# Expert weight splits of ScalarE and GpSimd, moved half a step later in the attention loop

## The chip, the cores and the metric

The kernel runs on one core of one Trainium2 chip: TensorE (PE) for matmuls, VectorE (DVE), ScalarE (ACT), GpSimd (POOL), and SyncE (SP), which here only issues DMAs. Each engine works through its own queue of instructions in order, and semaphores tie the queues together. The metric is the device time of one execution, in microseconds; lower is better.

## The reference, cut to what matters

16 samples, each of an image and 128 text rows of 192 numbers. The image becomes 16 tokens (five shifted copies, layer norm, a product). Then, over 144 rows a sample:

```python
h = concat([tok(x), txt], axis=1)                 # 16 x 144 x 192
h = h + attn(layernorm(h))                        # 12 heads of 16
h = h + ffn(layernorm(h))                         # 8 experts, top 2 of each row
# ffn: probs = softmax(x @ router_w.T); weights, sel = top_k(probs, 2)
#      y = gelu(x @ w1[e]) @ w2[e] for the chosen e; out[row] += weight * y
```

w1 is 8 x 192 x 768 and w2 is 8 x 768 x 192, in float32.

## The kernel before, in words

All is written out by hand: one queue an engine, the order of the Python code is the order of the queue, and each wait names a semaphore and a count. There are three stages: the image tokens (to about 57 us), the attention loop (57 to 262 us), and the experts (the rest).

**The attention loop** has eight steps, k = 0 to 7 (STEPS is 8), each with two samples. The first step and the last are written out, steps 1 to 6 run in a hardware loop of three rounds with two steps each. A step has two halves. In its first half the second sample of the step (n = 2k + 1) has its scores computed, in its second half the first sample of the next step (n = 2k + 2). A half goes like this. TensorE computes the scores (`scores`, line 560; `image_scores`, line 570). VectorE takes maxima over them (`maxima`, line 1248). TensorE turns the negated maxima (`minus_max`, lines 577 and 580). ScalarE copies them out (`aux`, line 958). TensorE computes the scores again, transposed and with the maxima taken off (`scores_t`, line 591; `image_scores_t`, line 601). ScalarE takes exponentials (`exps`, lines 967 and 969). In the next half TensorE weighs the values with them (`weighted`, lines 622 and 624), and VectorE normalises (`normalise`, line 1270 its first part). In between, TensorE projects the next step's queries and keys, one `chunk` (line 550) at a time: ScalarE evicts it (`half`, lines 949 and 952) and VectorE makes the low part of it (`low`, lines 1236 and 1238).

**The routing** of the two samples of step k - 1 goes through step k beside this: statistics, normalised rows (`post_rows`, line 1306 and on), their transposes, the router's logits. In the second half VectorE takes the top two (`route`, parts 0 to 4), ScalarE an exponential (`post_exp`, line 990), VectorE the denominators and gates (parts 5 to 7, lines 1349 to 1354), then `post_pos`: line 1362 computes each row's place and raises dv_place, lines 1365 and 1367 go on with it, and line 1369 writes the positions and raises dv_pos. TensorE's chunk 2 waits for dv_place, since it writes the bank that line 1362 reads. GpSimd waits for dv_pos and writes the rows to their experts' regions of memory with four indirect DMAs (`scatter`, line 1717).

**The expert weights** come in during the loop, expert k in step k, in four parts (PARTS): 0 and 1 are w1 in two pieces of 768 columns, 2 and 3 are w2, with 768 and 384 columns. SyncE loads them into `stage` (`weights`, lines 407 to 414). ScalarE copies each as float16 (`split_high`, line 997, raises ac_split); GpSimd subtracts that copy from the stage and keeps the rest as a second float16 (`split_low`, line 1726, raises po_split). The stage has three slots. Part 3 uses part 0's slot, so its load waits until part 0 has been subtracted (po_split at 4k + 1), and the next expert's loads wait until part 3 has been (po_split at 4k). Behind each expert's loads SyncE stores the finished rows of an earlier step (`residual_rows`).

**The handover.** Behind the loop SyncE loads the first slots of rows (line 441), TensorE transposes them (line 791) and multiplies them with the experts' weights (`up`, line 806; `down`, line 821). GpSimd first makes a small table of what is loaded (`few`), which SyncE waits for. Semaphores at which two engines' orders meet: ac_exp, pe_ST, pe_PV (exponentials, transposed scores, weighted values), pe_A (the turned maxima, raised by line 580).

## Time and profile before

| what | value |
|---|---|
| median of 3 runs | 479.16 us (469.34 to 481.75) |
| the profiled execution | 470.6 us, of which 468.8 us are the span |
| TensorE matmul busy | 383.4 us, 82% of the span |
| TensorE weight load busy | 308.4 us, 66% |
| VectorE busy | 265.9 us, 57% |
| ScalarE busy | 213.8 us, 46% |
| GpSimd busy | 212.2 us, 45% |
| mean granted TensorE clock | 0.902 of 2.4 GHz |

The profile is of one execution. A row of a timeline has the start and the duration in microseconds, the engine, the line, the operation, what it writes and reads, and how many instructions were put together; in brackets, how long the engine had stood idle, and whose semaphore ended that. "Remote" means that the semaphore rose at a time at which no instruction of the program ended. PEclk is the granted TensorE clock as a share of full speed: 1.00 is 2.4 GHz, 0.50 is 1.2 GHz, and anything between is a mean over both. The first sample's scores start at 57 us, step 1 at 87.8, step 2 at 109.6, step 3 at 135.5, and the last step at 239.7.

### The profile page before, as it was taken

Reading aid. Unit: us, or ns where it says so; the run is one execution under the profiler, and the core shown is the slowest. Engines: PE = TensorE matmul, PEld = TensorE weight load, DVE = VectorE, ACT = ScalarE, POOL = GpSimd, SP = SyncE. Lnnn points to the kernel's source line nnn. Section 1 sums busy time; section 2 is a strip of 40 time slices with the busy share of each in tenths; the row PEclk is TensorE's granted clock in tenths of the full one; section 3 lists DMA queues with packets and bytes.
Section 4 is the critical chain, followed back from the end, with each engine's and each line's share of the span. In section 5 each row is a group of like instructions: output and inputs, shape, how many; then the busy total and the mean of one; then the engine's idle time right before and its main releaser. Section 6 shows DMA issues by size and latency. Waiting matters only on the chain.

```text
span 468.8 us, 13794 instructions
## 1 busy us (share of the span) xinstructions
PE 383.4 (82%) x4727; PEld 308.4 (66%) x4727; DVE 265.9 (57%) x827; ACT 213.8 (46%) x460; POOL 212.2 (45%) x305
## 2 busy tenths in 40 slices
PE   1896599898987989697987687268999999999791
PEld 1794366665765657474655675157989898998671
DVE  3897447685775867666765392083544455344330
ACT  4333355564554646463544273065454345444330
POOL 4762014245445454546447456323354355444522
PEclk9998779999797979898897797769999999999987
DMA  8943001314132040504141213342434443343321
GB/s 237 244 112 101 2 1 52 103 36 138 36 84 86 22 147 0 169 0 135 34 122 48 71 61 69 114 101 36 54 61 62 67 55 61 61 60 50 47 35 17
DMA packets 29325, 35.04 MB, mean 75 GB/s; under 512 B 3603, under 2 KB 25540, under 8 KB 29284
## 3 DMA queue, kind: packets, MB, share of 16 engines
q1 hardware_dynamic: 20355, 25.52, 19.6%
q0 software_dynamic: 8352, 8.14, 11.7%
q10 hardware_dynamic: 576, 0.80, 0.5%
q8 instruction: 30, 0.49, 0.4%
q14 instruction: 12, 0.09, 0.1%
HBM read 22.54 MB, written 11.91 MB: 73 GB/s over the span
## 4 chain that ended last, share of the span: by engine, by line
PE 56%; DVE 13%; issue 9%; DMA 6%; ACT 5%; POOL 4%; another core or an unknown queue 4%; SPq 1%; ACTq 1%; POOLq 1%; DVEq 0%
PE bank L806 14%; PE bank L821 13%; PE bank L550 6%; PE bank L591 4%; PE bank L636 3%; PE bank L622 3%; PE bank L624 2%; DMA stage<-a_w 2%; PE bank L601 2%; PE bank L612 2%; DMA out<-xt,area 2%; PE bank L791 2%; DVE w1s L1193 1%; DMA w1s<-a_tok_mask 1%
## 5 line engine op out<-in xcount | busy, mean ns | idle before, releaser
L1826 POOL DMA_INDIRECT out<-xt,area x46 | 72.1, 1568 | 99.2 <-DVE xt L1483 61.5
L806 PE MATMUL bank<-area,w1s 128*128 128x256 f16 (+1 forms) x750 | 86.9, 275 | 15.8 <-ACT area L1081 15.1
L806 PEld LDWEIGHTS bank<-area,w1s 128*128 x750 | 71.6, 102 | 26.7 <-issue 16.6
L1074 ACT ACTIVATE area<-bank 128x512 f16<-128x512 f32 (+1 forms) x75 | 42.3, 564 | 94.9 <-PE bank L806 75.8
L821 PE MATMUL bank<-w2s,area 128*128 x828 | 74.1, 247 | 2.0 <-issue 1.3
L821 PEld LDWEIGHTS bank<-w2s,area 128*128 128x128 f16 x828 | 66.2, 98 | 6.0 <-issue 3.2
L1465 DVE TENSOR_TENSOR area<-area 128x512 f16<-128x512 f32 (+1 forms) x75 | 46.3, 643 | 40.6 <-ACT area L1075 35.9
L550 PE MATMUL bank<-xt,wqk 128*128 (+1 forms) x255 | 46.7, 325 | 0.8 <-DVE xt L1223 0.8
L967 ACT ACTIVATE area<-bank 128x432 f32<-128x432 f32 x64 | 32.2, 532 | 27.4 <-PE bank L591 21.8
L1717 POOL DMA_INDIRECT routed_rows<-area x36 | 35.9, 996 | 18.1 <-DVE area L1369 9.3
L591 PE MATMUL bank<-area 32*128 32x144 f16 x384 | 26.2, 252 | 19.5 <-ACT area L958 13.9
L1075 ACT ACTIVATE area<-bank 128x512 f32<-128x512 f32 (+1 forms) x75 | 42.0, 561 | 0.0
L1248 DVE TENSOR_REDUCE area<-bank 128x3 f16<-128x432 f32 x64 | 35.8, 602 | 3.7 <-PE bank L560 3.6
L1702 POOL COPY area<-xt 128x128 f16 (+1 forms) x48 | 13.7, 324 | 48.9 <-PE bank L612 45.0
L591 PEld LDWEIGHTS bank<-area 32*128 32x128 f16 x384 | 16.5, 105 | 28.1 <-ACT area L958 14.3
L1726 POOL TENSOR_TENSOR w2s<-stage,w2s 128x768 f32 (+3 forms) x16 | 20.4, 1280 | 30.8 <-ACT w2s L997 30.8
L1726 POOL TENSOR_TENSOR w1s<-stage,w1s 128x768 f32 (+1 forms) x16 | 26.2, 1638 | 17.3 <-ACT w1s L997 17.3
L550 PEld LDWEIGHTS bank<-xt,wqk 128*128 128x128 f16 x255 | 24.2, 108 | 12.3 <-issue 2.5
L1483 DVE TENSOR_SCALAR xt<-bank,area 128x192 f32<-128x192 f32 x38 | 14.3, 414 | 26.7 <-PE bank L821 26.7
L636 PE MATMUL bank<-wp,area 128*128 128x192 f32 x108 | 25.3, 377 | 2.2 <-DVE area L1236 2.2
L1270 DVE STREAM_TRANSPOSE area<-bank 128x448 f32<-128x448 f32 x16 | 10.4, 649 | 24.8 <-remote 19.3
L1629 POOL TENSOR_TENSOR rs<-ve,nhalf 128x2 f32<-128x2 f32 (+1 forms) x13 | 11.4, 881 | 27.1 <-DVE ve L1297 12.5
(241 smaller groups left out, 699.3 us busy)
## 6 DMA issues: line engine op xcount, KB each, us to landing
stage<-a_w SPq DMA_DIRECT2D x16, 384.0 KB
stage<-a_w SPq DMA_DIRECT2D x24, 192.0 KB, 2.5
area<-routed_rows SPq DMA_DIRECT2D x21, 196.0 KB
w2s<-a_tok_w SPq DMA_DIRECT2D x3, 720.0 KB, 13.8
h<-a_txt SPq DMA_DIRECT2D x2, 768.0 KB, 14.9
out<-h SPq DMA_DIRECT2D x8, 192.0 KB
routed_rows<-area SPq DMA_DIRECT2D x5, 196.0 KB, 3.3
w1s<-a_halo SPq DMA_DIRECT2D x1, 972.0 KB, 4.8
```

Of the source, the lines that this page charges most:

```text
L550: last = mm(bank[first_bank(i, c)][:, 0:2 * S], wqk[:, k, c, :], xt[:, t, cols], start=n == 0, stop=n == 4)
L591: last = mm(bank[2 + c][:, S * j:S * j + S], key, amax[u][r, :] if k == 2 else qs[par][r, j, u, :], start=k == 0, stop=k == 2)
L636: last = mm(bank[u][:, 0:D], src(j), wp[:, j, :], start=j == 0, stop=j == HJ - 1)
L806: last = mm(o, w, xe[q][:, t, 0:rows], start=n == 0, stop=n == 4)
L821: last = mm(bank[7][:, D * h:D * h + D], g[q][:, at:at + P], w, start=f == 0 and k == 0 and g is gh, stop=f == FC - 1 and k == 1)
L1074: actf(chunks_of(gh[q], b, rows), src, ACT.Gelu_apprx_tanh)
L1075: actf(chunks_of(g32[b], 0, rows), src, ACT.Gelu_apprx_tanh).then_inc(ac_g, 1)
L1248: last = v.tensor_reduce(mmax[u][:, c, 0:HJ], by_j(2 + c), AX, ALU.max)
L1465: v.tensor_tensor(chunks_of(gl[q], b, rows), chunks_of(g32[b], 0, rows), chunks_of(gh[q], b, rows), ALU.subtract).then_inc(dv_gl, 1)
L1717: g.indirect_dma_start(routed[:, :], bass.IndirectOffsetOnAxis(ap=at[:, u, k:k + 1], axis=0), rows[:, u, k, :], None).then_inc(row_st, 16)
L1726: g.tensor_tensor(lo, stage[:, slot_, 0:size], hi, ALU.subtract).then_inc(po_split, 1)
L1826: g.indirect_dma_start(out[:, :], bass.IndirectOffsetOnAxis(ap=xr[p][:, h, ROW_ID:ROW_ID + 1].bitcast(U32), axis=0), yb[p][:, h, :], None, ...
```

## The change

In ScalarE's queue part 0's split leaves the first half of the step, and parts 1 and 2 leave the end of the first half. All three now stand in the second half, from behind its last exponential: part 0 ahead of the eviction of chunk 1, part 1 behind it, part 2 behind the copy of the values, ahead of `post_exp`. Part 3's split moves from the end of step k to the first half of step k + 1, where part 0's was. In GpSimd's queue part 3 of the step before stands ahead of the rest of the step, and parts 0 to 2 follow in a row ahead of `scatter`. In the last step ScalarE has parts 0 to 2 at the end, and part 3 behind the handover's first copies; TensorE waits for parts 0 and 1 of the last expert ahead of the first up product, and for all ahead of the first down product. Nothing is added or taken away in number. SyncE's code is unchanged, but its waits on po_split end at other places: the load of part 3 and the store of rows behind it wait for a subtraction in the second half of the step.

```diff
--- before.py
+++ after.py
@@ -839,7 +839,7 @@
             post_router(STEPS - 2, 1)
             pe.wait_ge(dv_h, 2 * STEPS)
             out_project(2 * STEPS + 1, 0, lambda j: oti[:, j, 1, :])
-            pe.wait_ge(po_split, 4 * E)
+            pe.wait_ge(po_split, 4 * E - 2)
             up(0, 0, es[0])
             post_rank(STEPS - 2, 1)
             slot_t(1, 1)
@@ -851,6 +851,7 @@
             post_router(STEPS - 1, PV)
             up(1, 1, es[1], SR, (4, 5))
             post_router(STEPS, 0, x2_last)
+            pe.wait_ge(po_split, 4 * E)
             down(0, 0, es[0], SR, (0,))
             post_rank(STEPS - 1, PV, other)
             down(0, 0, es[0], SR, (1,))
@@ -1016,7 +1017,8 @@
                 n = k * 2 + 1
                 if not last_:
                     half(k + 1, 1 - par, 2)
-                split_high(k, 0)
+                if not first:
+                    split_high(k - 1, 3)
                 if not last_:
                     half(k + 1, 1 - par, 3)
                 if last_:
@@ -1040,10 +1042,9 @@
                     value_rows(n, 1)
                     if not first:
                         post_x2(k - 1, 1)
-                split_high(k, 1)
-                split_high(k, 2)
                 if last_:
-                    split_high(k, 3)
+                    for part in range(3):
+                        split_high(k, part)
                     return
                 n = k * 2 + 2
                 aux(n, 0, 0)
@@ -1054,12 +1055,14 @@
                 exps(n, 0, 2)
                 exps(n, 0, 3)
                 exps(n, 0, 4)
+                split_high(k, 0)
                 half(k + 2, par, 1)
+                split_high(k, 1)
                 image_sums(n - 1, 1)
                 value_rows(n, 0)
+                split_high(k, 2)
                 if not first:
                     post_exp(k - 1)
-                split_high(k, 3)
 
             attention(step, act)
             def gelus(s, q, rows=SR, banks=range(3)):
@@ -1089,6 +1092,7 @@
             slot_x(0, 0)
             post_x2(STEPS - 2, 1)
             image_sums(2 * STEPS - 1, 1)
+            split_high(STEPS - 1, 3)
             post_exp(STEPS - 2)
             nc.scalar.preload_act_table(ACT.Gelu_apprx_tanh)
             gelus(0, 0, SR, (0, 1))
@@ -1773,24 +1777,24 @@
                 first, last_ = isinstance(k, int) and k == 0, isinstance(k, int) and k == STEPS - 1
                 if not last_:
                     image_rows(k * 2 + 2, 0)
-                else:
+                if not first:
+                    split_low(k - 1, 3)
+                if last_:
                     few()
-                    wait_alone(pool, dv_var, k)
-                    powers(0, 2).then_inc(po_rs, 1)
-                split_low(k, 0)
-                if last_:
-                    rows_twice(k - 1)
-                    for n in range(1, 4):
-                        split_low(k, n)
-                    return
                 if not first:
                     wait_alone(pool, dv_var, k)
                     powers(0, 2).then_inc(po_rs, 1)
+                if last_:
+                    for part in range(3):
+                        split_low(k, part)
+                    rows_twice(k - 1)
+                    split_low(k, 3)
+                    return
                 image_rows(k * 2 + 3, 1)
                 if not first:
                     rows_twice(k - 1)
-                for n in range(1, 4):
-                    split_low(k, n)
+                for part in range(3):
+                    split_low(k, part)
                 if not first:
                     scatter(k - 1)
```

ScalarE, the end of the second half of a loop step, before: line 949 is the eviction of chunk 1, 982 and 976 the copies of the image rows' sums and of the values, 990 the routing's exponential.

```order
L949 ACTIVATE area<-bank,bqlo,cst 128x288
L982 ISA
L982 ACTIVATE area<-area 128x3x16
L975 REGISTER_ALU
L976 ACTIVATE area<-bank 128x12x16
L990 ACTIVATE area<-area 128x16
L997 ISA
L997 ACTIVATE w2s<-stage 128x384
```

The same place now, where every line has a number one higher. One more split, of w1s, stands just ahead of the first row.

```order
L950 ACTIVATE area<-bank,bqlo,cst 128x288
L996 ISA
L998 ISA
L998 ACTIVATE w1s<-stage 128x768
L983 ISA
L983 ACTIVATE area<-area 128x3x16
L976 REGISTER_ALU
L977 ACTIVATE area<-bank 128x12x16
L998 ISA
L998 ACTIVATE w2s<-stage 128x768
L991 ACTIVATE area<-area 128x16
```

The exponential, which stood ahead of the only split, now has three of 768 columns ahead of it, one of them ahead of chunk 1's eviction.

GpSimd, from the copy of the row numbers (line 1711, above) to the row writes, before:

```order
L1726 TENSOR_TENSOR w1s<-stage,w1s 128x768
L314 REGISTER_ALU
L1726 ISA
L1726 TENSOR_TENSOR w2s<-stage,w2s 128x768
L314 REGISTER_ALU
L1726 ISA
L1726 TENSOR_TENSOR w2s<-stage,w2s 128x384
L1717 DMA routed_rows<-area 20736x196 x4
```

And now, with line 1730 for 1726 and 1721 for 1717:

```order
L1730 TENSOR_TENSOR w1s<-stage,w1s 128x768
L314 REGISTER_ALU
L1730 ISA
L1730 TENSOR_TENSOR w1s<-stage,w1s 128x768
L314 REGISTER_ALU
L1730 ISA
L1730 TENSOR_TENSOR w2s<-stage,w2s 128x768
L1721 DMA routed_rows<-area 20736x196 x4
```

Three subtractions of 768 columns, each waiting for its split above, stand ahead of the row writes in place of two and one of 384 columns.

GpSimd, start of the last step, now (before, the small table's line 1752, now 1756, followed the row writes at once):

```order
L1721 DMA routed_rows<-area 20736x196 x4
L352 REGISTER_ALU
L352 COMPARE_AND_BRANCH
L1730 TENSOR_TENSOR w2s<-stage,w2s 128x384
L1756 TENSOR_TENSOR area<-area,cst 1x64
```

Part 3 of the seventh expert has come in between.

## Rows read from the trace of the kernel before

**Rows 1.** Windows: PE, PEld, DVE, ACT, POOL busy (count), PEclk, DMA, GB/s.
```profile
84.00:108.00 24.00, 22.07 (x371) 15.78 (x364) 17.39 (x55) 15.08 (x36) 8.96 (x14) 1.00 0.24 68
...
134.00:160.00 26.00, 22.02 (x347) 15.73 (x346) 17.45 (x60) 12.99 (x29) 13.11 (x18) 0.87 0.26 76
```

**Rows 2.** Who waited for whom, 60 to 250 us: total, times, longest.
```profile
DVE area L1270 <- remote: 19.3, 6, 3.6
...
ACT w1s L997 <- DMA stage<-a_w: 21.4, 7, 4.6
```

**Rows 3.** Chain of waits in step 3: start, us, what.
```profile
140.49 2.21 another core or an unknown queue
```

**Rows 4.** ScalarE, second half of step 2: start, us, instruction [idle before, releaser].
```profile
125.92 0.83 ACT L997 ACTIVATE w1s<-stage 128x768 f32 x1
126.65 0.83 ACT L997 ACTIVATE w2s<-stage 128x768 f32 x1
128.00 0.28 ACT L958 ACTIVATE area<-bank 64x144 f16<-64x144 f32 x1 [0.52 <-PE bank L580]
...
133.60 0.21 ACT L990 ACTIVATE area<-area 128x16 f32<-128x16 f32 x1
```

**Rows 5.** ScalarE, first half of step 3.
```profile
139.25 0.84 ACT L997 ACTIVATE w1s<-stage 128x768 f32 x1 [2.95 <-DMA stage<-a_w]
...
142.72 0.28 ACT L958 ACTIVATE area<-bank 64x144 f16<-64x144 f32 x1 [2.23 <-remote]
```

**Rows 6.** TensorE, first half of step 3.
```profile
138.50 0.18 PE L580 MATMUL bank<-negid,area 16*32 16x16 f16 x2
...
143.06 0.42 PE L591 MATMUL bank<-area 32*128 32x144 f16 x4 [3.55 <-ACT area L958]
```

**Rows 7.** GpSimd, end of step 2 and after.
```profile
134.42 0.93 POOL L1726 TENSOR_TENSOR w2s<-stage,w2s 128x384 f32 x1 [4.22 <-ACT w2s L997]
136.69 1.05 POOL L1717 DMA_INDIRECT routed_rows<-area  x1 [1.34 <-DVE area L1369]
...
140.58 0.96 POOL L1717 DMA_INDIRECT routed_rows<-area  x1 [0.30 <-issue]
```

**Rows 8.** TensorE at line 864, behind the loop.
```profile
293.30 0.17 PE L864 MATMUL bank<-area,ones 128*1 128x8 f16 x1
```

**Rows 9.** GpSimd's last row write.
```profile
296.88 0.96 POOL L1717 DMA_INDIRECT routed_rows<-area  x1 [0.30 <-issue]
```

**Rows 10.** VectorE behind the loop.
```profile
286.41 0.19 DVE L1365 TENSOR_TENSOR area<-area 128x32 f32<-128x32 f32 x1
...
299.50 0.15 DVE L1534 COPY area<-bank 1x8 f32<-1x8 f32 x1 [10.69 <-remote]
```

**Rows 11.** VectorE, end of step 2.
```profile
134.48 0.17 DVE L1362 TENSOR_TENSOR area<-bank,cst 128x16 f32<-128x16 f32 x1
134.68 0.71 DVE L1365 TENSOR_TENSOR area<-area 128x32 f32<-128x32 f32 x1
...
135.70 0.19 DVE L1369 TENSOR_REDUCE area<-area 128x4 uint32<-128x32 f32 x1
```

**Rows 12.** TensorE, end of step 2.
```profile
134.82 0.78 PE L550 MATMUL bank<-xt,wqk 128*128 x5
135.53 0.41 PE L560 MATMUL bank<-area 32*128 32x144 f16 x12
```

**Rows 13.** TensorE, steps 1 and 2.
```profile
87.82 0.38 PE L560 MATMUL bank<-area 32*128 32x144 f16 x12
...
90.76 0.18 PE L580 MATMUL bank<-negid,area 16*32 16x16 f16 x2
...
109.64 0.38 PE L560 MATMUL bank<-area 32*128 32x144 f16 x12
```

**Rows 14.** ScalarE, first half of step 1.
```profile
92.30 0.27 ACT L958 ACTIVATE area<-bank 64x144 f16<-64x144 f32 x1
```

**Rows 15.** GpSimd, last step.
```profile
253.40 1.63 POOL L1726 TENSOR_TENSOR w1s<-stage,w1s 128x768 f16<-128x768 f32 x1
```

## The prediction

> **What bounds the kernel now.** The change lives in the attention loop, so I read that first. The windows show what a step costs: step 1 is full of matmuls at a granted clock of 1.00, while the later steps take 26 us with the same work and a clock of 0.87 [rows 1]. Next come the waits, where the reader is to see two candidates for that difference: ScalarE waits seven times for the staged weights, 21.4 us in all, and VectorE waits six times for something that the profile calls remote, 19.3 us in all [rows 2]. Six is the number of steps from 2 to 7, so the second one repeats once a step too. The chain of waits settles which of them ends last: behind the weights' DMA and a projection's eviction it has 2.21 us of "another core or an unknown queue" [rows 3]. With one core and no such queue, this must be a semaphore that came long after the instruction that raises it.
>
> ScalarE's and GpSimd's own order has to be read in both halves of a step. In the second half of step 2 the splits of parts 1 and 2 start 0.73 us apart (125.92, 126.65), and behind them ScalarE still idles 0.52 us before TensorE releases the next aux copy: there they are free. The routing's exponential (line 990) starts at 133.60 [rows 4]. In the first half of step 3 the split of part 0 waits 2.95 us for its DMA and starts at 139.25; it is over at 140.1, and the line 952 eviction behind it by 140.5. Still the aux copy starts only at 142.72, released by "remote" [rows 5]. That copy waits for the line 580 matmuls, which were done at 138.68; TensorE stands still until 143.06 [rows 6]. So TensorE's semaphore arrives 4.0 us late. What runs beside it: GpSimd writes four row tiles to memory, from 136.69 to 141.54, and the semaphore comes 1.2 us after the last [rows 7]. Is it those writes, or the staged weights that land in the same microseconds? Behind the loop GpSimd writes eight row tiles with no weights in flight. TensorE's line 864 matmul is done at 293.5 [rows 8], GpSimd's last write ends at 297.84 [rows 9], and VectorE's copy of that matmul's result starts at 299.50, after 10.69 us on "remote" [rows 10]. The row writes alone do it. So in steps 2 to 7 ScalarE's wait for the staged weights ends 2.2 us or more before the wait that counts, or level with it, and removing it there frees nothing.
>
> **The change, part by part.** *Part 0 leaves the first half.* In steps 2 to 7: nothing, because the late semaphore covers it. Only step 1, which has no row writes, gains: aux there starts at 92.30, though TensorE was ready at 90.94 [rows 13, 14]. That is -1.4 us, once.
>
> *Parts 1 and 2 leave the gap ahead of the second sample's aux:* nothing, they were free there [rows 4].
>
> *Parts 0, 1 and 2 now stand between the last exponential and the routing's exponential.* Three copies at 0.73 us each put line 990 up to 2.2 us later. VectorE's rows say who waits: the routing's denominator, then line 1362, which releases the semaphore dv_place, at 134.48, 0.67 us behind line 990's end [rows 4, 11]. TensorE's next projection (line 550, chunk 2) starts at 134.82 and waits for exactly that semaphore; the next step's scores follow at 135.53 [rows 12]. There is no cover: TensorE's queue has nothing else until dv_place comes. Lower end 1.8 us (a few tenths of ScalarE's own idle time swallowed), by the rows 2.2 us.
>
> *GpSimd's three subtractions move to the same place,* 1.63 us each, from about 133.6 to 138.5. VectorE's line 1365 takes 0.71 us in each of the six steps where it starts inside a subtraction, and 0.19 us where GpSimd is not subtracting; the one shown starts at 134.68 and ends at 135.39, 0.04 us behind GpSimd's subtraction (134.42 + 0.93) [rows 7, 10, 11]. That reads as waiting for the end of GpSimd's instruction, not as a fixed surcharge. If so, line 1365, which would now start near 136.9, waits until 138.5, and line 1369 (the rows' places, 135.70) comes 3.1 us later instead of 2.2. It releases GpSimd's row writes, and their end releases TensorE's late semaphore, which sets the rest of the step. The Trainium skill, "SBUF — State Buffer", in its section on SBUF's two separate sides, says the same of a VectorE instruction with two SBUF inputs beside a GpSimd one: whoever comes first holds the shared pair of ports for the whole instruction; by it the step would pay the 3.1. By a fixed surcharge it would pay 2.2.
>
> Per step then 1.8 to 3.1 us. I take 2.5: TensorE's path (2.2) and the row writes' path (up to 3.1) both have to be met, and the second may be softened if semaphores are held a little later. Six steps (second halves of 1 to 6): +15.0.
>
> *Step 0's second half:* the projection eviction behind the first split is 0.73 us later, and TensorE's output projection waits for it through VectorE: +0.7.
>
> *Part 3 moves to the next step.* Its DMA is issued behind part 0's subtraction (about 135.4) and lands some 3 us later, just as ScalarE comes to it; any rest lies under the late semaphore: nothing in steps 2 to 7. In the last step GpSimd's subtraction of part 3, 0.93 us [rows 7], stands ahead of the small table and of part 0's subtraction at 253.40 [rows 15], which SyncE waits for before it loads part 3, stores residual rows and loads the experts' first slots: +0.9. ScalarE's last split falls into its idle time there, and the new wait of TensorE ahead of the first down product stands behind a whole up product: nothing for both, and if that cover were gone, 1.5 us once (a split and a subtraction). SyncE's residual stores slip by half a step, and nobody waits for them before the end.
>
> *What stays uncertain:* the late semaphores themselves. With the weights' DMAs no longer beside the row writes they could come sooner; bounds are nothing and the whole 4 us.
>
> Sum: 15.0 + 0.7 - 1.4 + 0.9 = +15.2 us on the profiled execution's 470.6 us, so 485.8 us, or 3.2% more. The median of the runs shown is 479.16, 8.6 above the profiled one; on it the forecast is **494 us**.
>
> **The rivals.** *A: faster.* The late semaphores need row writes and weight DMAs together. Then the first halves lose their stall once the loads come after the writes. A step without it took 21.8 us (87.82 to 109.64) with 1.4 us of ScalarE's wait in it, one with it 25.9 (109.64 to 135.53) [rows 12, 13]: 5.5 saved, 2.5 paid, six times, so -18.0 + 0.2 = -17.8 and 461 us. It decides if the semaphores come less than about 1.5 us late. For it: in the six steps both kinds of transfer run together. Against it: rows 8 to 10. Chance 0.15.
>
> *B: no change.* The half clock moves. A granted 0.87 over 26 us is 6.8 us at 1.2 GHz in each slow step, against none in step 1 [rows 1], and it sets in around the stall, so TensorE then does up to 3.4 us of work at half speed. The change adds idle time of 1 to 2 us ahead of the next scores. If that makes the clock fall earlier, the slow stretch lies over the wait for the row writes, where it costs nothing, and comes back sooner: up to 2 us a step, -12, which leaves +3 and 482 us. With VectorE's and TensorE's slack larger than I read, the same result. Chance 0.24.
>
> *C: much slower.* The added idle time gives a second slow stretch instead, 3 us a step on top: +33, 512 us. The Trainium skill, "TensorE: Matmul & The Clock Gate", in the section on oscillation, describes such a loop, in which each wait lets the clock fall and the next work starts slow; it speaks against any change that lengthens a wait of TensorE. Step 1's short waits did not lower the clock, the 3.55 us one of step 3 did [rows 1, 6]. Chance 0.07.
>
> *D: the change doesn't do what it says:* part 3's load comes late and ScalarE waits for it in the next step as it did for part 0. Under the late semaphore this costs nothing, so it ends at my forecast.
>
> **How the numbers follow.** The forecast has 0.54, A 0.15, B 0.24, C 0.07. The forecast's own range is 490 to 498 by the bounds of 1.8 and 3.1, some 3 us wider each way since the runs shown differ by 12 us among themselves. Taking in B and the nearer part of C gives 472 to 506; A and the far part of C are left out. 2% is about what a measurement of this kernel can tell from no change; from 479 that is 470 to 489. Slower by more: the forecast and C, 0.6; within: B and a little of the forecast's low end, 0.24; faster 0.16.
>
> **What would show it.** Right: in steps 2 to 7 the aux copy is still released by "remote" 1 us or so behind the last row write; ScalarE's wait for the stage is nearly gone; TensorE's chunk 2 projection waits 1 to 2 us for line 1362; line 1365 lasts over 1 us; a step takes 28 us or more. Wrong: "remote" gone from the waits, or a step of under 25 us; or a granted clock of 1.00 in the loop.

## The result and the profile after

The changed kernel takes 482.75 us (median of 10 runs, 477.22 to 485.58); the kernel before, run beside it, takes 476.38 us (10 runs, 467.55 to 481.75). The ratio is 1.025, 95% interval 1.020 to 1.031. The forecast was 494 us with a range of 472 to 506, which is 1.032 of the time before. The profiled execution took 478.93 us with a span of 477.1 us and a mean granted clock of 0.921, against 470.6, 468.8 and 0.902 before. So the change costs 8.3 us by the profiles, where the sum said 15.2; 2.5% of the profiled 470.6 us would be 12 us, so the two profiled executions lie closer together than the runs do, and what follows accounts for their 8.3. The range also holds the 476.38 us of the kernel before: what the result bears out is the direction and the ratio. (Ratios leave disturbed runs out, so they can differ from a quotient of two medians.)

A ruler for everything that follows: TensorE's line 560 (the first scores of a sample) starts once per sample, that is twice per step. "First half" runs from the first to the second of a step's two starts, "second half" from there to the next step's.

| us | before | after |
|---|---|---|
| second halves, step 0 / step 1 / steps 2 to 6 | 10.32 / 10.43 / 10.42 | 10.93 / 13.17 / 12.57 |
| first halves, steps 1 to 6 | 11.39, 15.47, 16.15, 14.79, 15.54, 15.96 | 10.36, 13.19, 14.73, 14.69, 14.73, 14.69 |
| mean step, steps 3 to 6 | 26.03 | 27.28 |
| last start of line 560 to the end | 229.1 | 232.2 |

The second halves gain 14.1 us in all and the first halves lose 6.9. The windows that answer to [rows 1] (same columns) show step 1 and step 3: the slow steps' clock is 0.94 now, not 0.87.

```profile
86.50:110.00 23.50, 20.97 (x348) 14.45 (x348) 18.38 (x56) 13.18 (x30) 10.76 (x16) 0.96 0.33 95
...
135.80:163.00 27.20, 21.86 (x348) 15.56 (x347) 19.24 (x61) 13.08 (x30) 12.49 (x19) 0.94 0.25 71
```

The waits from 60 to 250 us, as in [rows 2] (total, times, longest). ScalarE's wait for the staged weights has gone from 21.4 us to 3.1, and VectorE's for "remote" from 19.3 to 2.7. "Remote" ahead of ScalarE's exponentials has grown from 5.2 us (line 967) to 15.2 (line 968), and TensorE's wait for line 1366, which is line 1362 of the kernel before, is new. The first row is of the kernel before, the others are of the changed one:

```profile
ACT area L967 <- remote: 5.2, 2, 2.9
```
```profile
ACT area L968 <- remote: 15.2, 4, 4.0
...
PEld bank L550 <- DVE area L1366: 9.5, 6, 1.6
...
ACT w2s L998 <- DMA stage<-a_w: 3.1, 2, 2.1
DVE area L1274 <- remote: 2.7, 2, 1.3
```

ScalarE from the second half of step 2 into step 3, as in [rows 4, 5] (start, us, instruction, idle before and releaser). Three splits stand between the last exponential and the routing's (line 991). In step 3 part 3's split waits for nothing, the aux copy (line 959) is released by TensorE at once, and the exponentials behind it wait 3.59 us for "remote":

```profile
130.56 0.87 ACT L998 ACTIVATE w1s<-stage 128x768 f32 x1
...
131.77 0.88 ACT L998 ACTIVATE w1s<-stage 128x768 f32 x1
...
132.85 0.89 ACT L998 ACTIVATE w2s<-stage 128x768 f32 x1
133.58 0.26 ACT L991 ACTIVATE area<-area 128x16 f32<-128x16 f32 x1
...
136.44 0.51 ACT L998 ACTIVATE w2s<-stage 128x384 f32 x1
...
139.91 0.28 ACT L959 ACTIVATE area<-bank 64x144 f16<-64x144 f32 x1 [0.58 <-PE bank L580]
143.78 0.53 ACT L968 ACTIVATE area<-bank 128x432 f32<-128x432 f32 x1 [3.59 <-remote]
```

GpSimd's subtractions and row writes, as in [rows 7]. The last write ends at 142.67, and the held semaphore comes 1.1 us later:

```profile
131.65 3.23 POOL L1730 TENSOR_TENSOR w1s<-stage,w1s 128x768 f32 x2 [7.74 <-ACT w1s L998]
134.84 1.63 POOL L1730 TENSOR_TENSOR w2s<-stage,w2s 128x768 f32 x1
137.82 1.05 POOL L1721 DMA_INDIRECT routed_rows<-area  x1 [1.35 <-DVE area L1373]
...
141.71 0.96 POOL L1721 DMA_INDIRECT routed_rows<-area  x1 [0.30 <-issue]
```

VectorE and TensorE at the end of step 2, as in [rows 11, 12]. Line 1369 is line 1365 of the kernel before: 0.71 us then, 1.51 now, and it ends with GpSimd's third subtraction (134.84 + 1.63 = 136.47). Line 1358 ahead of it ends with the second one (131.65 + 3.23 = 134.88):

```profile
134.34 0.56 DVE L1358 TENSOR_TENSOR area<-area 128x4 f32<-128x4 f32 x1
134.82 0.16 DVE L1366 TENSOR_TENSOR area<-bank,cst 128x16 f32<-128x16 f32 x1
135.02 1.51 DVE L1369 TENSOR_TENSOR area<-area 128x32 f32<-128x32 f32 x1
...
136.83 0.19 DVE L1373 TENSOR_REDUCE area<-area 128x4 uint32<-128x32 f32 x1
```
```profile
135.04 0.79 PE L550 MATMUL bank<-xt,wqk 128*128 x5 [1.28 <-DVE area L1366]
135.76 0.46 PE L560 MATMUL bank<-area 32*128 32x144 f16 x12
```

Behind the loop, SyncE's queue: the part 3 load of the last expert, a store, then the first slots' rows. In the kernel before these stand at 255.21, 255.91 and 259.19 us. Counted from the last start of line 560 (239.67 before, 244.89 after), the first is 1.76 us later.

```profile
262.19 0.37 SPq L414 DMA_DIRECT2D stage<-a_w  x1
262.89 0.40 SPq L419 DMA_DIRECT2D out<-h  x1
266.09 2.37 SPq L441 DMA_DIRECT2D area<-routed_rows  x4
```

### The profile page after: what moved, and what is told of

It is laid out like the page before. It is cut to its first block, busy times and chain, and to the rows that moved or that the text cites. A ratio compares the mean times of both kernels' runs of the same rounds, so it can differ in the third digit from the quotient of the medians.

```text
span 477.1 us, 13801 instructions
## 1 busy us (share of the span) xinstructions
PE 379.1 (79%) x4727; PEld 302.9 (63%) x4727; DVE 280.5 (59%) x827; ACT 211.5 (44%) x460; POOL 210.6 (44%) x305
## 3 DMA queue, kind: packets, MB, share of 16 engines
q1 hardware_dynamic: 20355, 25.52, 19.3%
## 4 chain that ended last, share of the span: by engine, by line
PE 47%; issue 14%; DVE 13%; ACT 8%; DMA 6%; POOL 4%; another core or an unknown queue 3%; ACTq 1%; SPq 1%; POOLq 1%; DVEq 0%
PE bank L821 12%; PE bank L806 11%; PE bank L550 5%; DMA out<-xt,area 3%; PE bank L622 3%; PE bank L624 3%; PE bank L591 3%; PE bank L636 2%; PE bank L612 2%; DMA area<-routed_rows 2%; PE bank L791 1%; ACT area L968 1%; DVE w1s L1197 1%; ACT area L950 1%
## 5 line engine op out<-in xcount | busy, mean ns | idle before, releaser
L806 PEld LDWEIGHTS bank<-area,w1s 128*128 x750 | 70.7, 100 | 25.8 <-issue 15.2
L550 PE MATMUL bank<-xt,wqk 128*128 (+1 forms) x255 | 45.6, 320 | 10.3 <-DVE area L1366 7.7
L1706 POOL COPY area<-xt 128x128 f16 (+1 forms) x48 | 12.7, 303 | 51.6 <-PE bank L612 48.6
L591 PE MATMUL bank<-area 32*128 32x144 f16 x384 | 22.5, 228 | 14.9 <-ACT area L959 14.8
L1487 DVE TENSOR_SCALAR xt<-bank,area 128x192 f32<-128x192 f32 x38 | 14.3, 414 | 26.6 <-PE bank L821 26.6
L636 PE MATMUL bank<-wp,area 128*128 128x192 f32 x108 | 23.6, 357 | 7.0 <-DVE area L1240 7.0
L591 PEld LDWEIGHTS bank<-area 32*128 32x128 f16 x384 | 14.6, 95 | 22.5 <-ACT area L959 14.1
L1240 DVE SCALAR_TENSOR_TENSOR area<-bank,bq,area 128x288 f16<-128x288 f32 x26 | 13.4, 515 | 22.8 <-ACT area L950 22.8
L622 PE MATMUL bank<-area 128*128 128x144 f32 x96 | 24.3, 335 | 0.0
L636 PEld LDWEIGHTS bank<-wp,area 128*128 128x128 f32 x108 | 19.3, 212 | 7.8 <-DVE area L1240 7.8
```

What stands on the lines that cost most here:

```text
L550: last = mm(bank[first_bank(i, c)][:, 0:2 * S], wqk[:, k, c, :], xt[:, t, cols], start=n == 0, stop=n == 4)
L591: last = mm(bank[2 + c][:, S * j:S * j + S], key, amax[u][r, :] if k == 2 else qs[par][r, j, u, :], start=k == 0, stop=k == 2)
L622: mm(o, vb[u][:, 4 * j:4 * j + 4, :], ptr[u][:, j, :], start=True, stop=True)
L636: last = mm(bank[u][:, 0:D], src(j), wp[:, j, :], start=j == 0, stop=j == HJ - 1)
L806: last = mm(o, w, xe[q][:, t, 0:rows], start=n == 0, stop=n == 4)
```

## The experiments

Four questions, twelve kernels. Steps are means of steps 3 to 6 as in the table above; "first" and "second" are typical halves there. The kernel before, run again beside each group, had medians of 470.8 to 474.5 us, so times of different rows are compared by their ratios.

| kernel | us | ratio to before (95%) | step | first | second |
|---|---|---|---|---|---|
| exponential first | 492.56 | 1.037 (1.031 to 1.042) | 28.07 | 17.4 | 10.43 |
| short subtractions | 479.40 | 1.014 (1.009 to 1.019) | 27.01 | 14.8 | 12.18 |
| small loads (of before) | 474.61 | no interval; before 474.54 | 26.34 | 15.9 | 10.42 |
| writes in turn | 488.06 | 1.025 (1.019 to 1.032) | 28.78 | 13.69 | 12.2 to 16.4 |
| gap in the writes (of before) | 469.33 | 0.998 (0.994 to 1.003) | 25.61 | 15.2 | 10.43 |
| writes in pairs (of after) | 475.15 | 1.017 (1.010 to 1.024) | 25.66 | 12.8 | 12.8 |
| spread | 459.31 | 0.968 (0.962 to 0.974) | 22.48 | 12.03 | 10.43 |
| spread, writes in a row | 472.18 | 1.011 (1.003 to 1.019) | 25.60 | 15.2 | 10.43 |
| spread, split ahead | 461.23 | 0.988 (0.976 to 0.999) | 23.13 | 12.2 | 10.96 |
| spread, beside the positions | 471.90 | 1.004 (0.999 to 1.008) | 25.27 | 13.4 | 11.64 |
| spread, few first | 457.78 | 0.978 (0.965 to 0.991) | 22.48 | 12.0 | 10.43 |
| spread, rows first | 454.22 | 0.963 (0.958 to 0.968) | 22.45 | 12.02 | 10.43 |

### What lengthens the second half: ScalarE's splits or GpSimd's subtractions?

**Exponential first.** Of the changed kernel, only ScalarE's order:

```diff
                exps(n, 0, 4)
-               split_high(k, 0)
                half(k + 2, par, 1)
-               split_high(k, 1)
                image_sums(n - 1, 1)
                value_rows(n, 0)
-               split_high(k, 2)
                if not first:
                    post_exp(k - 1)
+               for part in range(3):
+                   split_high(k, part)
```

> The changed kernel with ScalarE's three splits moved behind the routing's exponential and the copy of the values; GpSimd's queue as changed. My theory: the second half of a step falls from 12.6 us back to about 10.4, since the place computation is no longer behind three copies. GpSimd's subtractions then start about 1 us later (near 1 us after the exponential) and end later than before, so the row writes start about 1.9 us later against the scores, and the wait for TensorE's late semaphores moves into the first half: first half 15.5 to 16.5 instead of 14.7, a step 26 to 27 us, the whole 470 to 476 us in the profiled run. Rival (ScalarE's copies alone are the cost): the whole gain of 2.2 us a step stays, a step 25.1 us, 464 us. Rival (GpSimd's subtractions alone, through VectorE's line 1369, are the cost): nothing changes, 477 us.

The second half is 10.43 us again: its loss came from ScalarE's splits and from GpSimd's subtractions behind them, which moved with them; the next kernel parts the two. But the step grew to 28.07, which no theory expected. GpSimd's subtractions now start in the middle of VectorE's routing lines, and one group of two small additions lasts 3.22 us, until the second subtraction ends (142.56 + 3.24). VectorE's rows, then GpSimd's:

```profile
142.49 0.20 DVE L1368 TENSOR_TENSOR area<-area 128x32 f32<-128x32 f32 x1
142.60 3.22 DVE L1370 TENSOR_TENSOR area<-area 128x8 f16<-128x8 f16 x2
145.85 0.18 DVE L1372 TENSOR_REDUCE area<-area 128x4 uint32<-128x32 f32 x1
```
```profile
142.56 3.24 POOL L1729 TENSOR_TENSOR w1s<-stage,w1s 128x768 f32 x2 [9.41 <-ACT w1s L998]
...
147.55 1.05 POOL L1720 DMA_INDIRECT routed_rows<-area  x1 [0.16 <-issue]
```

The row writes start behind both, and ScalarE's exponentials wait for their end: they start at 153.46, after 4.30 us on remote. The half clock lasts 10.2 us in steps 3 to 5 and 13.7 in step 6. The theory had the direction right (row writes later against the scores, the wait in the first half), but the first half is 17.4 us where it said 15.5 to 16.5.

**Short subtractions.** For experts 1 to 6, GpSimd subtracts 32 of the 768 columns in parts 0 to 2; the rest of those low halves is left out, and filled with zeros ahead of the loop (the fills are not in these lines).

```diff
-  g.tensor_tensor(lo, stage[:, slot_, 0:size], hi, ALU.subtract)
+  w = size if n == 3 or isinstance(e, int) else 32
+  g.tensor_tensor(lo[:, 0:w], stage[:, slot_, 0:w], hi[:, 0:w], ALU.subtract)
```

> The changed kernel in which GpSimd subtracts only 32 columns of parts 0 to 2 for experts 1 to 6 and leaves the rest of the low weights zero (a part of the computation left out; also a fill of some 9 us in GpSimd's idle time ahead of the loop). ScalarE's copies stay whole. It measures GpSimd's share. My theory: line 1369 falls from 1.5 to 0.2 us and line 1358 from 0.56 to 0.17, so the row writes come 1.7 us earlier against the scores; the place computation comes only 0.4 us earlier, so the second half falls from 12.6 to about 12.1; the late semaphores of the first half come 1.3 us earlier, first half 13.4 to 13.9: a step about 26 us, 469 us. Rival (fixed: ScalarE's copies are all that counts): a step stays over 27 us.

The second half is 12.18 where it was 12.57: GpSimd's share of the 2.15 us is 0.4, ScalarE's the other 1.75. The step hardly changes (27.01, where 26 was expected), since the late semaphores stay and the half clock in the first halves of steps 4 to 6 is 6.8 us again.

### What makes the late semaphores, and what do they cost?

**Small loads.** The kernel before with the loop's weight loads cut to 16 columns; most of the experts' weights are left out.

```diff
-  sp.dma_start(s[:, 0, :], v[bass.ds(e * D, P), :])
+  sp.dma_start(s[:, 0, 0:c], v[bass.ds(e * D, P), 0:c])     # c = 16, and likewise the others
```

> The kernel before, in which the loop's loads of expert weights bring 16 columns in place of 768 and 384 (the rest of the staged weights stays that of the first expert: a part of the computation left out). ScalarE's wait for the stage falls to the fixed time of a DMA, and no weight traffic runs beside the row writes. My theory: the late semaphores remain, released about 1 us behind the last row write; they begin a little later, so the aux copy comes free and the exponentials are held in its place; the first half falls from 15.5 to 14 to 15 us at most, the second stays at 10.4: a step 24.5 to 25.5 us, 462 to 468 us. Rival A (weights and row writes together make the hold): a step falls to 21 to 22 us, below 450 us. Rival (nothing but the row writes counts): a step stays at 26 us.

ScalarE's split waits only 1.03 us for its weights, and the semaphore of the aux copy is 4.0 us late in step 3 as before (136.87, 140.88). The step is 26.34 us where the kernel before has 26.03: the theory's 24.5 to 25.5 missed, and the rival by which nothing but the row writes counts holds. Rival A of the prediction (writes and weight loads together) falls.

```profile
135.53 0.84 ACT L999 ACTIVATE w1s<-stage 128x768 f32 x1 [1.03 <-DMA stage<-a_w]
...
140.90 0.28 ACT L960 ACTIVATE area<-bank 64x144 f16<-64x144 f32 x1 [3.17 <-remote]
```

**Writes in turn.** Of the changed kernel, GpSimd's order: part 0, write 0, part 1, write 1, part 2, writes 2 and 3.

```diff
                for part in range(3):
                    split_low(k, part)
-               if not first:
-                   scatter(k - 1)
+                   if not first:
+                       scatter(k - 1, some=(part,) if part < 2 else (2, 3))
```

> The changed kernel in which GpSimd's four row writes no longer stand in a row behind three subtractions: subtraction 0, write 0, subtraction 1, write 1, subtraction 2, writes 2 and 3. If TensorE's semaphores are held only when three or more writes follow each other, the hold is gone or down to 1 us, the first half falls from 14.7 to 11 to 12 us, a step 24 us, about 455 us. If any write in flight holds them from 2 us on until the last has landed, the hold lasts longer than now (writes spread over 9 us instead of 5): first half 16 to 18 us, a step 29 us or more, about 490 us. My theory says nothing for sure between the two; from the two writes in a row that the expert stage makes without any late semaphore I expect the first, with 0.6 against 0.4.

The exponentials of step 3 are now released by TensorE, 1.54 us, not by "remote"; no semaphore in the loop comes more than 1.5 us late, and the first halves are 13.69 us with no half clock in steps 3 to 6. But GpSimd's later work (image rows, powers, the doubled rows) comes later in turn, and ScalarE waits for it through TensorE; the clock falls for 10.2 to 13.7 us in the second halves of steps 3, 4 and 6. In step 3 VectorE waits 3.15 us for GpSimd's powers, and TensorE 2.06 us for VectorE. The time and the step come near the figures of the second expectation (490 and 29 us), but not by its path: a longer hold does not show.

```profile
144.00 0.53 ACT L968 ACTIVATE area<-bank 128x432 f32<-128x432 f32 x1 [1.54 <-PE bank L591]
...
152.69 0.81 ACT L987 ACTIVATE area<-bank 128x768 f16<-128x768 f16 x1 [2.96 <-PE bank L647]
```

**A gap in the writes.** The kernel before with 14 tiny fills by GpSimd (0.48 us of work) between the second and the third row write.

```diff
-  scatter(k - 1)
+  scatter(k - 1, some=(0, 1))
+  for c in range(2, B):
+      g.memset(nhalf[:, c:c + 1], -0.5)
+  scatter(k - 1, some=(2, 3))
```

> The kernel before with 14 small fills by GpSimd between the second and the third of the four row writes of a step, so that no more than two writes stand in a row; nothing is left out. My theory (TensorE's semaphores are held while three or more row writes stand in a row, and this hold is what covers ScalarE's wait for the stage): 'remote' goes from ScalarE's waits in the first half; the aux copy of step 3 (142.72 us in the kernel before) is then released by TensorE, at 141 to 141.7, behind the split that still waits some 3 us for its weights. That gives 0.5 to 1.5 us for each of six steps: 462 to 468 us profiled, ratio 0.98 to 1.00. The half clock of 6.8 us per step gets shorter if it comes from TensorE standing still in the hold. Rival 1 (the writes count, not their being in a row): the hold stays, now until 1 to 1.6 us behind the last write, which is later by the fills: 470 to 476 us. Rival 2 (the hold is gone but VectorE's or TensorE's next wait stands at the same place): no change, 468 to 471 us.

No change in the time, which is rival 2's number; its condition, that the hold is gone, is met in step 3 only. In step 3 the aux copy stands right behind ScalarE's own queue, with no "remote", but the split ahead of it has waited 3.03 us for its weights, and the held semaphore (141.37, 1.1 us late) comes 0.5 us behind the end of that wait: the two end nearly together. This step is 25.2 us, where it was 26.6. In the other steps the semaphores still come up to 3.3 us late, so a gap of 0.9 us between the second and the third write does not always break the hold, and this run does not tell what the hold alone is worth.

```profile
140.89 0.84 ACT L997 ACTIVATE w1s<-stage 128x768 f32 x1 [3.03 <-DMA stage<-a_w]
141.64 0.48 ACT L952 ACTIVATE area<-bank,bq 128x288 f16<-128x288 f32 x1
142.02 0.27 ACT L958 ACTIVATE area<-bank 64x144 f16<-64x144 f32 x1
```

**Writes in pairs.** The changed kernel with GpSimd's subtraction of part 2 (1.65 us) between the second and the third write.

```diff
-  for part in range(3):
-      split_low(k, part)
-  scatter(k - 1)
+  split_low(k, 0)
+  split_low(k, 1)
+  scatter(k - 1, some=(0, 1))
+  split_low(k, 2)
+  scatter(k - 1, some=(2, 3))
```

> The kernel after with GpSimd's subtraction of part 2 between the second and the third row write instead of ahead of all four; nothing is left out. Theory (the held semaphore is what the first half of a changed step waits for, 141.31 to 143.75 us in step 3): the exponentials' wait for 'remote' (3.6 us) becomes 1 to 2 us for TensorE, and the first half shrinks by 1 to 2.4 us; GpSimd's rows come 1.6 us later, which has slack of 2.5 us at its image rows. Sum 465 to 473 us profiled against 478.9, ratio to before 0.985 to 1.01. Line 1369 also loses one of the subtractions beside it, 0 to 0.4 us per step more. Rival (as in the kernel with writes and subtractions in turn: GpSimd's later work becomes the bound): 479 to 489 us.

The step falls from 27.28 to 25.66 us and the profiled execution from 478.9 to 470.2, as expected; but the ratio, 1.017 where 0.985 to 1.01 was expected and the changed kernel has 1.025, says that less of it holds over many runs, and the two intervals overlap. No semaphore comes more than 2.2 us late. The second halves keep their 12.57 and more.

### Both waits away at once

**Spread.** The experiments say: no split ahead of the routing's exponential, no subtraction beside VectorE's lines behind it, no more than two writes in a row, and no split that waits for its load. So w1's two parts go back into the gap ahead of the second sample's aux, part 2 stands behind the exponential on ScalarE and between the write pairs on GpSimd, and part 3 stays where the change put it. The loads follow the slots as they come free.

```diff
 # ScalarE, from the kernel after
                    post_x2(k - 1, 1)
+               split_high(k, 0)
+               split_high(k, 1)
...
-               split_high(k, 0)
                half(k + 2, par, 1)
-               split_high(k, 1)
                image_sums(n - 1, 1)
                value_rows(n, 0)
-               split_high(k, 2)
                if not first:
                    post_exp(k - 1)
+               split_high(k, 2)
 # GpSimd as in the kernel with writes in pairs
 # parts 0 and 1 change names, so that slot 1's part comes first
```

> A new order, from the kernel after; nothing is left out. ScalarE: part 3 of the last expert at the start of the first half (as after), two parts of w1 in the gap behind post_x2 (as in the kernel before), part 2 behind post_exp in the second half. GpSimd: the two parts of w1 behind rows_twice, row writes 0 and 1, part 2, row writes 2 and 3. The loads follow the slots as they come free. Theory: no split ahead of post_exp, so the second half is 10.4 to 10.6 us again (12.57 after); no wait for the stage in the first half and no hold, so the first half is 12.5 to 14 us (14.7 after). A step of 23 to 24.5 us against 27.3: 454 to 465 us profiled, ratio to before 0.96 to 0.985. Rival 1 (splits in the gap push the second sample's aux copy, and with it the half, as much as the waits they replace): a step of 25.5 to 26 us, 468 to 472 us. Rival 2 (GpSimd's part 2 between the writes makes image rows and powers late, or the loads come late at the gap): 475 to 485 us.

The steps beat the expectation: 22.48 us, 12.03 and 10.43. There is no half clock between step 1 and the last step; the window of step 3 has a clock of 1.00. The semaphores that come late do so by 0.9 to 1.6 us, and no wait of TensorE in the loop's steps is over 1.2 us. In this order no split waits over 0.3 us for its load either.

```profile
123.40:145.80 22.40, 20.54 (x348) 14.52 (x347) 17.36 (x60) 13.23 (x30) 12.87 (x19) 1.00 0.29 90
```

The next three kernels each undo one part of it.

**Spread, writes in a row** (`scatter(k - 1)` whole, part 2's subtraction behind it).

> The spread kernel (ScalarE's splits apart, row writes in two pairs with part 2 between) with one part undone: the four row writes in a row, part 2 behind them. Theory (four writes in a row hold TensorE's semaphores): the first sample's aux copy or exponentials wait for 'remote' again, 2 to 3.5 us in each of six steps, and the clock halves in some; a step of 24.5 to 26 us against 22.5; 468 to 478 us profiled against 459.4. Rival (the hold is covered, or the writes now end before TensorE's results are wanted; the splits' places alone made the gain): 458 to 463 us.

The hold is back and costs 3.1 us per step, half clock included (3.4 to 6.8 us of it). Of GpSimd's rows the first and the last write: 133.06 to 137.91. ScalarE's and VectorE's rows: three TensorE semaphores in a row come late, the last two within 1.1 us of 137.91.

```profile
133.06 1.05 POOL L1727 DMA_INDIRECT routed_rows<-area  x1 [5.90 <-DVE area L1377]
...
136.95 0.96 POOL L1727 DMA_INDIRECT routed_rows<-area  x1 [0.30 <-issue]
```
```profile
136.64 0.50 ACT L958 ACTIVATE area<-bank,bq 128x288 f16<-128x288 f32 x1 [3.03 <-remote]
138.81 0.28 ACT L964 ACTIVATE area<-bank 64x144 f16<-64x144 f32 x1 [1.67 <-remote]
```
```profile
138.92 0.65 DVE L1278 STREAM_TRANSPOSE area<-bank 128x448 f32<-128x448 f32 x1 [2.82 <-remote]
```

**Spread, split ahead** (part 2's split ahead of `post_exp`, not behind it).

> The spread kernel with one part undone: ScalarE's split of part 2 stands ahead of post_exp, as the third split of the changed kernel does, not behind it. Theory (a split ahead of post_exp is paid in full through lines 1357 to 1377 and the second chunk's addition, 1.75 us for three): the second half is 0.7 to 0.8 us longer, 11.2 in place of 10.43, six or seven times: 463 to 466 us profiled against 459.4. Rival (one split fits into the half's slack, only the second and third cost): 0 to 0.2 us per step, 459 to 461 us.

The second half is 10.96, not 10.43: one split ahead of the exponential costs 0.53 us, the 0.7 to 0.8 of its length probably less what VectorE had idle. Over the steps that is 0.65 us. By the time it can't be told from the kernel with few first, run beside it, whose loop is that of the spread kernel (ratios 0.988 and 0.978, intervals overlapping); the halves tell it.

```profile
130.17 0.83 ACT L1003 ACTIVATE w2s<-stage 128x768 f32 x1
130.91 0.20 ACT L996 ACTIVATE area<-area 128x16 f32<-128x16 f32 x1
```

**Spread, beside the positions.** GpSimd waits for the routing's exponential ahead of w1's two subtractions:

```diff
                    rows_twice(k - 1)
+                   wait_alone(pool, ac_sm, k)
                split_low(k, 0)
                split_low(k, 1)
```

> The spread kernel with one part undone: GpSimd's two subtractions of w1 wait for post_exp, so that they run beside VectorE's lines from the gate to the positions, as three of the changed kernel do; ScalarE's order stays. Nothing else changes. Theory (a VectorE operation of those lines waits for the end of a GpSimd subtraction that has begun): one or two of lines 1357 to 1377 last 1 to 3.3 us instead of 0.2 to 0.35, and the next residual, the second half and the row writes come as much later: 1 to 3 us per step, 465 to 478 us profiled. Rival (the price was small since a line waits for one subtraction at most for part of it, as the 0.8 us in the changed kernel): 0.3 to 0.8 us per step, 461 to 465 us.

A step is 2.8 us longer. Two VectorE lines that take 0.17 and 0.19 us in the spread kernel last 1.48 and 1.51, ending with one subtraction each (132.68 + 3.23 = 135.91 for the second):

```profile
132.85 1.48 DVE L1362 TENSOR_TENSOR area<-area 128x4 f32<-128x4 f32 x1
134.26 0.16 DVE L1370 TENSOR_TENSOR area<-bank,cst 128x16 f32<-128x16 f32 x1
134.45 1.51 DVE L1373 TENSOR_TENSOR area<-area 128x32 f32<-128x32 f32 x1
```
```profile
132.68 3.23 POOL L1736 TENSOR_TENSOR w1s<-stage,w1s 128x768 f32 x2 [8.69 <-issue]
```

TensorE's projection stands behind the first of them (its half is 1.2 us longer), the row writes and the next residual behind the second (the next first half is 1.4 longer).

### What sets the handover behind the loop?

**Spread, few first** (in the last step `few()` ahead of part 3's subtraction).

> The spread kernel with the last step's work on the early slots (few) ahead of GpSimd's subtraction of part 3 (0.93 us), not behind it. Theory (the handover hangs on few: the first slot's load and TensorE's wait for it follow it): the first slot's rows come 0.9 us earlier and the end too, 458 to 459 us profiled. Rival (the load of the first slot waits for the row writes, not for few): nothing, 459 to 460 us. The difference is under what the rounds can tell; the trace's times of few, of the slot's load and of TensorE's first chunk turn tell it.

The theory fell. few ends 0.9 us earlier against the last start of line 565, and TensorE's first chunk turn starts 27.28 us behind that start, 25.54 in the spread kernel. Between stands SyncE's queue: the last part 3's load waits for GpSimd's subtraction of slot 0's part (20.78 us behind that start, 19.08 in the spread kernel), and the first slots' rows are queued behind it. With few first, GpSimd subtracts the seventh expert's part 3 later, so the load of the part of w1 that follows it into slot 0 starts 15.16 us behind that start in place of 8.22, and GpSimd is done with that part 1.7 us later. Yet from the last start of line 565 to the end it is 233.5 us here and 233.8 in the spread kernel: this delay of the first chunk turn is not seen at the end.

**Spread, rows first** (SyncE: the last expert's part 3 load behind the rows of the first four slots).

> The spread kernel with one more change: the load of the last expert's part 3 stands behind the loads of the first four slots' rows on SyncE's queue, not ahead. Theory (in the spread kernel TensorE's first chunk turn waits 11.81 us for the first slot's rows, issued at 246.71 us, 3.9 us behind part 3's load, which waits for GpSimd's subtraction ending at 242.6, although few, which gives the rows' places, is done at 238.7; the same queue sets the handover of the kernel before, 255.21 to 259.19, and of the changed one, 262.19 to 266.09): the rows' loads are issued at 239 to 242, the first chunk turn runs 4 to 7 us sooner relative to the last half's start, and 3 to 7 us of the span go: 451 to 456 us profiled against 459.4. Rival (the stretch behind it is set by VectorE's residuals and the routing of the last samples, dv_tab, and takes the gain back): 457 to 460 us with the first chunk turn earlier.

SyncE's rows; the load of part 3 now follows the rows' loads, and loses nothing:

```profile
238.84 1.94 SPq L452 DMA_DIRECT2D area<-routed_rows  x4
240.88 0.40 SPq L404 DMA_DIRECT2D stage<-a_w  x1
```
```profile
241.28 0.82 PE L803 MATMUL bank<-id,area 128*128 128x128 f16 x6 [5.77 <-DMA area<-routed_rows]
```

From the last start of line 560's counterpart to the end: 229.9 us, where the spread kernel has 233.8 and the four variants of it 232.3 to 234.3. The time is 454.22 us, the best of all kernels here: 0.963 of the kernel before (0.958 to 0.968). That interval overlaps the spread kernel's, so the gain of 3.9 us rests on the profiled executions.

## Why the prediction was right, and where its steps were not

**The three splits ahead of the exponential: right.** Priced at 1.8 to 2.2 us per second half; they cost 1.75 (short subtractions against before), just under the lower bound, and 0.53 for one alone. The path was the one named: line 991, VectorE's gate lines, line 1366, TensorE's projection with a wait of 1.28 us.

**GpSimd beside VectorE: right in mechanism, smaller in this place than priced.** Line 1369 waits for the end of the subtraction, 1.51 us instead of 0.71, and a fixed surcharge is out: the same line took 0.19, 0.71 and 1.51 us, and a pair of additions 3.22, the longer ones up to the end of GpSimd's instruction. The Trainium skill, "SBUF — State Buffer", in its section on SBUF's two separate sides, says that the pair of ports is held for the whole instruction; the traces agree, with 1.48 and 1.51 us for two lines beside two subtractions. In the second half this weighs 0.4 us, all of it in line 1358 ahead of the projection's semaphore (0.56 us instead of 0.17). The 2.5 chosen for a second half measured 2.15 in steps 2 to 6 and 2.74 in step 1, so the second halves cost 14.1 us with step 0's 0.61, where 15.7 was forecast. The rest of the wait, at line 1369, falls behind the projection's semaphore and lands in the next first half; in the spread kernel, where nothing covers it there, two subtractions so placed cost 2.8 us a step.

**"Nothing" for the first halves of steps 2 to 7: this step failed.** They got 0.1 to 1.4 us shorter in steps 3 to 6 and 2.3 in step 2, with step 1 (forecast -1.4, measured -1.0) 6.9 us in all; the forecast had 1.4. The prediction held that the late semaphore would release the aux copy as before. It released the exponentials instead: in step 3 the aux copy came at once (139.91), TensorE computed the scores of line 591 under the hold, and the exponentials started at 143.78. This freed little by itself. The first exponential starts, counted from line 560:

| us | before, steps 2 to 6 | after, steps 2 to 6 |
|---|---|---|
| line 560 to the first exponential | 7.53, 8.83, 7.24, 8.29, 7.95 | 7.57, 8.02, 7.98, 8.02, 7.97 |
| from there to the end of the first half | 7.94, 7.31, 7.55, 7.25, 8.02 | 5.62, 6.71, 6.72, 6.72, 6.72 |
| half clock in that second part | 6.8, 3.7, 6.0, 3.4, 5.3 | 0, 3.4, 3.4, 3.4, 3.4 |

Over steps 3 to 6 the wait that counts ends 0.1 us earlier on average (8.08 before, 8.00 after), and 0.8 of the 0.9 us come behind it. Step 2 shows most plainly where from: the exponential starts at the same place, the half clock lay behind it before (6.8 us) and lies ahead of it now, around the wait, and 2.3 us are saved. That is rival B's idea, that the slow stretch moves under a wait, at the size that B gave it (up to 2 us) in this one step. In steps 3 to 6 the half clock behind the exponential falls from 4.6 to 3.4 us on average. Two steps of the changed kernel (5.62 us with none, 6.71 with 3.4) price that at about 0.3 us per microsecond, so by this estimate it makes 0.4 of the 0.8; the rest is open. Step 5 has 3.4 us in both kernels and still gains 0.5. The prediction had also read step 3 for all steps: the aux copy waits 2.23 us for "remote" there, but 0.83, 2.47 and 1.65 in steps 4 to 6, and in step 2 it was the exponentials that "remote" released. Which of TensorE's semaphores a run of writes catches is not settled: in step 3 TensorE finished what aux waits for 2.0 us behind the first write's start in both kernels.

**What the late semaphore covers.** The prediction called ScalarE's wait for the stage worthless since the hold covers it. That is shown: with small loads that wait falls from 21.4 to 8.9 us in all (2.95 to 1.03 in step 3), the hold stays, and the step is 26.34 us. What the hold alone is worth in the kernel before is not shown, since the gap of 0.9 us left most of it. The splits' places alone, with the hold left (spread, writes in a row), give 0.4 us a step of 26.0; the short gap in the kernel before gives 0.4; the spread kernel, with both the places and a gap of a whole subtraction, 3.5. In its order the parting of the writes is worth 3.1 us of that, in the changed kernel's order (writes in pairs) 1.6. A kernel with the old places and the long gap was not run.

**The handover: mis-sized.** +0.9 us was forecast for part 3's subtraction ahead of few; from the last start of line 560 to the end it was +3.1. SyncE's load of part 3 is 1.76 us later: 0.9 for the subtraction, and 0.9 because the row writes themselves start later (137.82, 2.06 us behind line 560, where it was 1.16), which the sum charged to the steps alone. Some 1.3 us more come up between 300 us and the end, and no run here tells whether they belong to the change: the five kernels with this handover take 231.3 to 235.2 us from that start to the end, the three with the one before 228.1 to 229.1. So it did get longer, but its size is told to a few microseconds only.

**Outside the sum:** before step 0's second half the two profiled executions already differ by 2.0 us in favour of the changed kernel. With -1.6 (second halves), -5.5 (first halves), +2.2 (handover) and -2.0, the forecast of +15.2 becomes the measured +8.3. It was luck that the misses have both signs and partly cancel, and that the runs differ by more than the profiled pair. Of the 11 us by which 494 is above the 482.75, 2.8 lie in the starting value: 479.16 us from three runs, 476.38 from ten.

Of what was to be seen: the stage wait nearly gone, the projection's wait and line 1369 came as said; "remote" at the aux copy and a step of 28 us did not (27.28). Rival C's second slow stretch appeared in none of the changed kernel's steps.

## What to carry to other kernels

When two waits on different engines end level, take both away before judging either: small loads and a short gap, each alone, gave -0.3 and 0.4 us here, and the order without either wait 3.5 us of a 26 us step and no half clock. Place a GpSimd instruction by what VectorE does until it ends, and a copy on ScalarE by who waits for the next small instruction in its queue. Behind a loop, look at what an in-order DMA queue has standing ahead of the load that everybody waits for.

## What the runs showed of the hardware

TensorE's semaphores, and in these traces only TensorE's (every wait that "remote" ends is for one of them), arrive up to 4.1 us late (6.0 us for line 864 behind the loop [rows 8, 10]) while GpSimd issues indirect row writes in a row, and most of the held ones are released 0.8 to 1.9 us behind the last one; some come earlier (in step 4 of the kernel before at 167.61, 0.5 us ahead of the last write's end). Neither the weights' loads (small loads) nor the number of writes alone decide it: with a 1.65 us subtraction between two pairs they come 0.9 to 1.6 us late in the spread kernel, and up to 2.1 in writes in pairs; with a gap of 0.9 us it is up to 3.3 us. Writes in a row cost the spread kernel 3.1 us per step, and 11 us by the profiled executions (470.65 against 459.56).

The granted clock followed the stalls: in the kernels before and after, and in the spread kernel with its writes in a row, every step from the third on had 3.4 to 6.8 us at 1.2 GHz; the spread kernel, whose TensorE waits in the loop are 1.2 us at most, had none.
